# Second attention: two heads interleaved value by value in the bias, probability and skewed tiles

## The chip, the cores and the metric

The kernel runs on one core of a Trainium2 chip. The metric is the time of one execution on the device in microseconds. Before the change it is 3653.9 us (median of 3 runs, 3652.88 to 3654.82).

## The reference

Two transformer layers, each an attention and a feed-forward part with a layer norm behind each. The change touches the attention of the second layer alone. Its input has 2 x 2048 tokens of 256 features, 16 heads of 16:

```python
rel = jnp.tril(idx[:, None] - idx[None, :])
rk = embk[rel]
rv = embv[rel]
att = jnp.einsum('bhtd,bhsd->bhts', q, k) * scale + jnp.einsum('bhtd,tsd->bhts', q, rk)
att = jnp.where(causal[None, None], att, -jnp.inf)
att = jax.nn.softmax(att, axis=-1)
y = jnp.einsum('bhts,bhsd->bhtd', att, v) + jnp.einsum('bhts,tsd->bhtd', att, rv)
```

The tables `embk` and `embv` have 256 rows, and a distance past the last row takes the last row. So for each query only a band of 256 keys next to the diagonal has a bias of its own, and of the values likewise.

## The kernel before

The second attention (`relative_attention_stage`, prefix `f_`) works in 32 units: a quad of 4 heads, a batch and a block of 512 queries, that is 4 tiles (t) of 128 queries. For each tile:

- L820, L952: two matmuls per pair of heads give the query's product with the reversed table (256 positions). VectorE copies a pair (512 columns) from its bank into the bias tile `RB` (128 x 4 heads x 256). There are 256 copies.
- L707: SyncE stores `RB` to the DRAM buffer `RS` (pitch 512 per head), between pads that hold -1e30 and 0.
- L716: SyncE loads it back into `BD` (128 x 4 x 384), each partition starting one value earlier than the one before. This skew turns positions into keys.
- L832, L962: the band's scores come from TensorE; one VectorE instruction per head (512 in all) adds the bias in place in `BD` and takes the maximum.
- L908: ACT applies the exponential in place in `BD`, one instruction per head with that head's maximum as bias (512 in all).
- L724, L733: SyncE stores the band's probabilities to the DRAM buffer `PS` and loads them back skewed the other way, into `REL` (128 x 4 x 256).
- L864: TensorE transposes 128 x 128 pieces of `BD` and `REL` into the bank `pST`; in the trace's names (moving operand first, then stationary) the tile is the stationary operand, loaded as weights, and the identity is the moving one. ACT copies the result to `PT` (L919), and L877 multiplies it with the values.
- L826, L956, L852, L922: the keys that lie further off than the band take no bias; they have scores for the maximum, and again transposed for the exponential.

Everything of one unit is prepared while the unit before is multiplied out. The order on each engine is written out by hand: `period_items` lists the score and bias items of the coming units, and they are spread over the key steps of the present one, three places to a step. SyncE issues all DMAs of the stage from one queue in a fixed order (from the loads of `REL` over the stores of probabilities and biases to the skewed loads), each behind the semaphore of what it needs. Buffers: 4 of `RB`, 8 of `BD`, 4 of `REL`, 3 banks for scores.

At the stage's start SyncE loads small tables, queries and keys, then issues 11 pads (L749 to L753, from `BD`'s last buffer), then the table `ES` in 6 transfers, and behind that the values; the first bias items wait for `ES`.

Of the kernel before, what the change touches and what calls it, by code (L numbers as in the profile page):

```python
# [586 lines left out]
def relative_attention_stage(nc, sem, pre, ident, AO, QKS, VS, RS, PS, src, finished):  # L587
# [64 lines left out]
    with ExitStack() as c:  # L652
# [6 lines left out]
        RB = [sb(f"RB{i}", [P, QUAD, MAXPOS]) for i in range(RBS)]  # L659
        BD = [sb(f"BD{i}", [P, QUAD, BAND]) for i in range(8)]  # L660
        REL = [sb(f"REL{i}", [P, QUAD, MAXPOS]) for i in range(4)]
# [10 lines left out]
        PAD = BD[7]  # L672
        pS = [ps(f"pS{i}", [P, 512]) for i in range(BANKS)]
# [5 lines left out]
        def _(sp):  # L679
# [22 lines left out]
            def store_bias(u, t):  # L702
                g = 4 * u + t
                sp.wait_ge(item_taken, number[("r", u, t, 1)] + 1)
                if g >= 4:
                    sp.wait_ge(r_loaded[(g - 4) % 8], 16 * ((g - 4) // 8 + 1))
                sp.dma_start(RS[g % 4, :, :, P:P + MAXPOS], RB[g % RBS][:, :, :]).then_inc(r_stored[g % 4], 16)  # L707

            def load_bias(u, t):
                g = 4 * u + t  # L710
                sp.wait_ge(r_stored[g % 4], 16 * (g // 4 + 1))
                if u >= 2:
                    sp.wait_ge(st_ready, 2 * (last_band[u - 2] + 1))
                skew = bass.AP(tensor=RS.tensor, offset=(g % 4) * P * QUAD * RPITCH + P - 1,
                               ap=[[QUAD * RPITCH - 1, P], [RPITCH, QUAD], [1, BAND]])
                sp.dma_start(BD[g % 8][:, :, :], skew).then_inc(r_loaded[g % 8], 16)  # L716

            def store_probs(u, t):
                g = 4 * u + t
                sp.wait_ge(pb_done, 4 * (g + 1))  # L720
                if slot_before[g] is not None:
                    h = slot_before[g]
                    sp.wait_ge(p_loaded[h % 4], 16 * (h // 4 + 1))
                sp.dma_start(PS[ps_slot[g], :, :, band_cols(u, t)], BD[g % 8][:, :, band_cols(u, t)]).then_inc(p_stored[g % 4], 16)  # L724

            def load_rel(u, t):
                g = 4 * u + t
                sp.wait_ge(p_stored[g % 4], 16 * (g // 4 + 1))
                if u:
                    sp.wait_ge(st_ready, 2 * (last_step[u - 1] + 1))  # L730
                skew = bass.AP(tensor=PS.tensor, offset=ps_slot[g] * P * QUAD * BAND + 1,
                               ap=[[QUAD * BAND + 1, P], [BAND, QUAD], [1, MAXPOS]])
                sp.dma_start(REL[g % 4][:, :, :], skew).then_inc(p_loaded[g % 4], 16)  # L733
# [14 lines left out]
            for s in range(RS_SLOTS):  # L748
                sp.dma_start(RS[s, :, :, P + MAXPOS:RPITCH], PAD[:, :, 0:P]).then_inc(pads, 16)  # L749
                sp.dma_start(RS[s, :, :, 0:P], PAD[:, :, P:2 * P]).then_inc(pads, 16)  # L750
            for s in range(2):
                sp.dma_start(PS[s, :, :, 0:P], PAD[:, :, P:2 * P]).then_inc(pads, 16)
            sp.dma_start(PS[0, :, :, P:2 * P], PAD[:, :, P:2 * P]).then_inc(pads, 16)  # L753
# [38 lines left out]
        def _(pool):  # L792
            for n, (t, value) in enumerate(((PAD[:, :, 0:P], BIG), (PAD[:, :, P:2 * P], 0.0), (KS[0][SROWS:SROWS + 2, :, :], 1.0),
# [8 lines left out]
        def _(pe):  # L802
# [39 lines left out]
            def scores(s, hh):  # L842
# [6 lines left out]
                for h in (2 * hh, 2 * hh + 1):  # L849
# [3 lines left out]
                    for t in range(lo, f0):  # L853
                        g = 4 * u + t
                        if kind == "rel":
                            if hh == 0 and h == 0 and j == 0:
                                pe.wait_ge(p_loaded[g % 4], 16 * (g // 4 + 1))
                            part = REL[g % 4][:, h, j * P:(j + 1) * P]
                        else:
# [3 lines left out]
                            part = BD[g % 8][:, h, c0:c0 + P]  # L863
# [32 lines left out]
        def _(act):  # L896
# [6 lines left out]
            def probs(u, t):  # L903
                g = 4 * u + t
                act.wait_ge(max_ready, g + 1)
                for h in range(QUAD):
                    part = BD[g % 8][:, h, band_cols(u, t)]
# [22 lines left out]
        def _(dve):  # L930
# [13 lines left out]
            def do_item(item):  # L944
# [4 lines left out]
                if kind == "r":  # L949
                    if g >= RBS and k == 0:  # L950
                        dve.wait_ge(r_stored[g % 4], 16 * (g // 4))
                    nc.vector.tensor_copy(RB[g % RBS][:, 2 * k:2 * k + 2, :], bank[:, :].rearrange("p (h j) -> p h j", h=2)).then_inc(item_taken, 1)  # L952
# [4 lines left out]
                elif kind == "b":  # L957
# [3 lines left out]
                    part = BD[g % 8][:, k, cols]  # L961
# [783 lines left out]
def build(nc, a, out):  # L1745

    with ExitStack() as ctx:
# [17 lines left out]
        with nc.sbuf_tensor("X", [P, TILES, C], F32) as X:  # L1765
# [6 lines left out]
            with ExitStack() as weights:  # L1772
                wt, fetch = {}, []
                for name, shape, d in (("BC", [P, C], spread(a["L0_attn_proj_b"])), ("WP", [P, 2, C], halves(a["L0_proj_wT"])),
# [12 lines left out]
                                 dram("RS", (RS_SLOTS, P, QUAD, RPITCH)), dram("PS", (PS_SLOTS, P, QUAD, BAND)),  # L1787
# [60 lines left out]
```

## Time and profile before

| | |
|---|---|
| median of 3 runs | 3653.9 us |
| the profiled execution | 3649.88 us |
| its span, first to last instruction | 3648.1 us |
| mean granted TensorE clock | 0.957 |
| TensorE busy (matmul) | 3168.5 us, 87% |
| VectorE busy | 2651.3 us, 73% |
| ACT busy | 2312.3 us, 63% |
| GpSimd busy | 239.7 us, 7% |
| DMA packets, bytes | 339,860, 468.05 MB |
| second attention | about 2002 to 3410 us |

Busy time is summed over the whole span, and the stages have different limits, so the stage of the change is read by itself. A busy TensorE is not TensorE at its peak: matmuls are pipelined, and the durations of two that follow one another overlap. A row of waits names the engine and line that waited, what released it, the time in all, how often and the longest. A row of a group of instructions gives line, engine, operation, output and inputs, count, busy time, mean ns of one, and the idle time before them with its releasers.

### The profile page before, as it was taken

The numbers are of one execution on the slowest core, as the hardware profiler recorded it, in microseconds if no ns is written. First come the engines' busy times: TensorE is split into PE (matmuls) and PEld (weight loads), VectorE is DVE, ScalarE is ACT, GpSimd is POOL, SyncE is SP. The second block draws the span as 40 slices with busy tenths as digits, with TensorE's granted clock in tenths as the row PEclk, the third lists the DMA queues.
The fourth block names the chain that finished last, engine by engine and source line by source line (L and its number), as shares of the span: only waits on it lengthen the run. The fifth ranks groups of instructions, "written<-read, shape, count | busy, mean of one in ns | idle before, by whom it ended". The sixth has DMA issues, their size and how long they took to land. (4 is left out here: it accounts for less than half of the span.)

```text
span 3648.1 us, 54987 instructions
## 1 busy us (share of the span) xinstructions
PE 3168.5 (87%) x19282; PEld 1291.3 (35%) x19282; DVE 2651.3 (73%) x5246; ACT 2312.3 (63%) x4147; POOL 239.7 (7%) x629
## 2 busy tenths in 40 slices
PE   9689999999999999997786498999898989989866
PEld 6312222222222222225564144444434444444422
DVE  7788888888888888844554496867768696867323
ACT  3157777777777777783333167677676767676544
POOL 0120000000000000004443100000000000000021
PEclk9789999999999999999999599999999999999989
DMA  5520101010101010000223897888878797976101
GB/s 186 159 64 10 39 10 38 10 38 10 39 10 38 10 39 10 6 1 12 70 73 125 259 306 252 269 278 278 270 263 289 241 321 234 304 251 212 53 12 46
DMA packets 339860, 468.05 MB, mean 128 GB/s; under 512 B 28208, under 2 KB 315024, under 8 KB 336528
## 3 DMA queue, kind: packets, MB, share of 16 engines
q1 hardware_dynamic: 339024, 463.10, 39.0%
q8 instruction: 152, 2.49, 0.3%
q10 hardware_dynamic: 576, 1.57, 0.2%
q14 instruction: 108, 0.88, 0.1%
HBM read 249.31 MB, written 214.70 MB: 127 GB/s over the span
## 5 line engine op out<-in xcount | busy, mean ns | idle before, releaser
L533 DVE TENSOR_REDUCE b_MX<-b_pS 128x2 f32<-128x1024 f32 x1024 | 1201.9, 1220 | 183.6 <-PE b_pS L452 183.6
L516 ACT ACTIVATE b_PT<-b_pST 128x512 f32<-128x512 f32 x2048 | 1063.7, 603 | 418.4 <-PE b_pST L471 418.4
L471 PE MATMUL b_pST<-b_QS,b_KS 98*128 98x512 bf16 (+1 forms) x2048 | 622.3, 386 | 6.7 <-ACT b_PT L516 6.3
L483 PE MATMUL b_pO<-b_PT,b_V 128*32 128x512 f32 x4096 | 546.4, 605 | 0.1
L956 DVE TENSOR_REDUCE f_MX<-f_pS 128x1 f32<-128x512 f32 (+3 forms) x896 | 472.4, 582 | 96.5 <-PE f_pS L826 94.1
L919 ACT ACTIVATE f_PT<-f_pST 128x768 f32<-128x768 f32 (+3 forms) x480 | 339.8, 718 | 303.8 <-PE f_pST L864 301.1
L922 ACT ACTIVATE f_PT<-f_pST 128x1024 f32<-128x1024 f32 (+2 forms) x448 | 371.1, 865 | 83.1 <-PE f_pST L852 81.8
L452 PE MATMUL b_pS<-b_KS,b_QS 64*128 64x512 bf16 x2048 | 332.9, 394 | 52.0 <-DVE b_MX L533 31.9
L471 PEld LDWEIGHTS b_pST<-b_QS,b_KS 98*128 98x128 bf16 (+1 forms) x2048 | 157.6, 97 | 618.9 <-ACT b_PT L516 529.5
L962 DVE CUSTOM_DVE_ANT_0 f_BD<-f_pS,f_BD 128x384 f32<-128x384 f32 (+2 forms) x512 | 256.3, 529 | 144.6 <-PE f_pS L832 122.9
L826 PE MATMUL f_pS<-f_KS,f_QS 96*128 96x512 bf16 (+3 forms) x896 | 279.2, 354 | 57.9 <-DVE f_RB L952 29.5
L877 PE MATMUL f_pO<-f_PT,f_V 128*32 128x512 f32 (+3 forms) x2560 | 304.2, 548 | 0.0
L908 ACT ACTIVATE f_BD<-f_BD,f_MR 128x384 f32<-128x384 f32 (+2 forms) x512 | 261.6, 589 | 54.5 <-DVE f_MR L969 54.5
L852 PE MATMUL f_pST<-f_QS,f_KS 98*128 98x512 bf16 (+3 forms) x896 | 257.1, 346 | 16.8 <-ACT f_PT L922 15.2
L864 PE MATMUL f_pST<-ident,f_BD 128*128 128x128 f32 x1440 | 242.3, 280 | 17.1 <-ACT f_BD L908 17.1
L952 DVE COPY f_RB<-f_pS 128x512 f32<-128x512 f32 x256 | 166.9, 685 | 67.0 <-PE f_pS L820 64.9
L452 PEld LDWEIGHTS b_pS<-b_KS,b_QS 64*128 64x128 bf16 x2048 | 93.8, 93 | 342.3 <-issue 196.1
L864 PEld LDWEIGHTS f_pST<-ident,f_BD 128*128 128x128 f32 x1440 | 175.3, 146 | 57.7 <-ACT f_BD L908 21.7
L826 PEld LDWEIGHTS f_pS<-f_KS,f_QS 96*128 96x128 bf16 x896 | 81.8, 98 | 258.5 <-DVE f_MX L956 152.6
L832 PE MATMUL f_pS<-f_KS,f_QS 96*128 96x384 bf16 (+2 forms) x512 | 149.6, 329 | 22.4 <-DVE f_MX L962 17.0
L864 PE MATMUL f_pST<-ident,f_REL 128*128 128x128 f32 x1024 | 134.9, 276 | 5.5 <-DMA f_REL<-PS 5.5
L864 PEld LDWEIGHTS f_pST<-ident,f_REL 128*128 128x128 f32 x1024 | 116.6, 141 | 23.5 <-ACT f_PT L922 6.7
(192 smaller groups left out, 2828.3 us busy)
## 6 DMA issues: line engine op xcount, KB each, us to landing
f_BD<-RS SPq DMA_DIRECT2D x128, 768.0 KB, 5.2
PS<-f_BD SPq DMA_DIRECT2D x112, 768.0 KB, 5.4
RS<-f_RB SPq DMA_DIRECT2D x128, 512.0 KB, 6.1
f_REL<-PS SPq DMA_DIRECT2D x128, 512.0 KB, 8.5
QKS<-a_PARTS SPq DMA_DIRECT2D x32, 384.0 KB, 4.4
b_QS<-QKS SPq DMA_DIRECT2D x384, 32.0 KB, 2.1
QKS<-m_PARTS SPq DMA_DIRECT2D x32, 384.0 KB, 4.4
f_QS<-QKS SPq DMA_DIRECT2D x192, 64.0 KB, 5.5
```

Of the source, the lines that this page charges most:

```text
L452: ins = nc.tensor.matmul(bank[:, e, :], QS[u % 4][rows, h, t * P:(t + 1) * P], KS[pair % 2][rows, h, chunk * BLK:(chunk + 1) * BLK], start ...
L471: nc.tensor.matmul(pST[n % ST_BANKS][:, :], KS[u // UNITS % 2][rows, h, j * P:(j + 1) * P], QS[u % 4][rows, h, :], start=True, stop=True). ...
L483: ins = nc.tensor.matmul(pO[DP * h:DP * (h + 1), :], V[pair % 2][:, j, DP * h:DP * (h + 1)], PT[s % PTS][:, h, :], start=(j == 0), stop=(j ...
L516: nc.scalar.activation(PT[s % PTS][:, h, :], pST[(QUAD * s + h) % ST_BANKS][:, :], ACT.Exp).then_inc(exp_done, 1)
L533: nc.vector.tensor_reduce(part, bank[:, :, :], AX_X, ALU.max).then_inc(item_taken, 1)
L826: ins = nc.tensor.matmul(bank[:, 0:hi - lo], q_of(h), KS[pair % 2][0:SROWS, h, lo:hi], start=True, stop=True)
L864: ins = nc.tensor.transpose(out[:, t * P:(t + 1) * P], part, ident[:, :])
L877: ins = nc.tensor.matmul(pO[DP * h:DP * (h + 1), lo * P:BLK], w, PT[s % PTS][:, h, lo * P:BLK], start=(s == first_step[u]), stop=(s == las ...
L908: nc.scalar.activation(part, part, ACT.Exp, bias=MR[u % 2][:, h, t:t + 1]).then_inc(pb_done, 1)
L919: nc.scalar.activation(PT[s % PTS][:, 2 * hh:2 * hh + 2, cols], pST[hh][:, :, cols], ACT.Copy).then_inc(exp_done, 1)
L922: nc.scalar.activation(PT[s % PTS][:, 2 * hh:2 * hh + 2, cols], pST[hh][:, :, cols], ACT.Exp).then_inc(exp_done, 1)
L956: nc.vector.tensor_reduce(MX[g % 2][:, h, 3 - cc:4 - cc], bank[:, 0:width], AX_X, ALU.max).then_inc(item_taken, 1)
```

## The change

Two heads of a quad are interleaved value by value: where a partition's row held head 0, 1, 2, 3 one behind the other, it now holds values of heads 0 and 1 in turn, then values of heads 2 and 3 in turn. The tiles `RB`, `BD` and `REL` and the DRAM buffers `RS` and `PS` take that layout, with the same bytes. DMAs see 2 rows of double length per partition instead of 4 (`flat`), and the skew steps two values per partition instead of one. The engines see one head as every second value (`of_head`): the bias copy writes with a step of two, and the add-and-maximum, the exponential and the transposes' weight loads read, and the first two also write, with a step of two values. Instruction counts, their order and the semaphores are as before.

```diff
@@ -656,9 +656,9 @@
         QS = [sb(f"QS{i}", [SROWS + 2, QUAD, BLK], BF16) for i in range(4)]
         V = [sb(f"V{i}", [P, BT, QUAD * DP]) for i in range(2)]
         PT = [sb(f"PT{i}", [P, QUAD, BLK]) for i in range(PTS)]
-        RB = [sb(f"RB{i}", [P, QUAD, MAXPOS]) for i in range(RBS)]
-        BD = [sb(f"BD{i}", [P, QUAD, BAND]) for i in range(8)]
-        REL = [sb(f"REL{i}", [P, QUAD, MAXPOS]) for i in range(4)]
+        RB = [sb(f"RB{i}", [P, 2, MAXPOS, 2]) for i in range(RBS)]
+        BD = [sb(f"BD{i}", [P, 2, BAND, 2]) for i in range(8)]
+        REL = [sb(f"REL{i}", [P, 2, MAXPOS, 2]) for i in range(4)]
         OT = [sb(f"OT{i}", [P, BLK]) for i in range(2)]
         MX = [sb(f"MX{i}", [P, QUAD, 5]) for i in range(2)]
         NEG, NHI, NLO = sb("NEG", [P, QUAD]), sb("NHI", [P, QUAD], BF16), sb("NLO", [P, QUAD], BF16)
@@ -670,6 +670,8 @@
         ET = [PT[0][0:D, i, 0:P].bitcast(BF16) for i in range(3)]
         EREST = PT[1][0:D, 0, 0:MAXPOS]
         PAD = BD[7]
+        of_head = lambda t, h, cols: t[:, h // 2, cols, h % 2]
+        flat = lambda t: t.rearrange("p a c e -> p a (c e)")
         pS = [ps(f"pS{i}", [P, 512]) for i in range(BANKS)]
         pST = [ps(f"pST{i}", [P, 2, 512]) for i in range(2)]
         pO = ps("pO", [P, 512])
@@ -704,16 +706,16 @@
                 sp.wait_ge(item_taken, number[("r", u, t, 1)] + 1)
                 if g >= 4:
                     sp.wait_ge(r_loaded[(g - 4) % 8], 16 * ((g - 4) // 8 + 1))
-                sp.dma_start(RS[g % 4, :, :, P:P + MAXPOS], RB[g % RBS][:, :, :]).then_inc(r_stored[g % 4], 16)
+                sp.dma_start(flat(RS[g % 4, :, :, P:P + MAXPOS, :]), flat(RB[g % RBS][:, :, :, :])).then_inc(r_stored[g % 4], 16)
 
             def load_bias(u, t):
                 g = 4 * u + t
                 sp.wait_ge(r_stored[g % 4], 16 * (g // 4 + 1))
                 if u >= 2:
                     sp.wait_ge(st_ready, 2 * (last_band[u - 2] + 1))
-                skew = bass.AP(tensor=RS.tensor, offset=(g % 4) * P * QUAD * RPITCH + P - 1,
-                               ap=[[QUAD * RPITCH - 1, P], [RPITCH, QUAD], [1, BAND]])
-                sp.dma_start(BD[g % 8][:, :, :], skew).then_inc(r_loaded[g % 8], 16)
+                skew = bass.AP(tensor=RS.tensor, offset=(g % 4) * P * QUAD * RPITCH + 2 * (P - 1),
+                               ap=[[QUAD * RPITCH - 2, P], [2 * RPITCH, 2], [1, 2 * BAND]])
+                sp.dma_start(flat(BD[g % 8][:, :, :, :]), skew).then_inc(r_loaded[g % 8], 16)
 
             def store_probs(u, t):
                 g = 4 * u + t
@@ -721,16 +723,16 @@
                 if slot_before[g] is not None:
                     h = slot_before[g]
                     sp.wait_ge(p_loaded[h % 4], 16 * (h // 4 + 1))
-                sp.dma_start(PS[ps_slot[g], :, :, band_cols(u, t)], BD[g % 8][:, :, band_cols(u, t)]).then_inc(p_stored[g % 4], 16)
+                sp.dma_start(flat(PS[ps_slot[g], :, :, band_cols(u, t), :]), flat(BD[g % 8][:, :, band_cols(u, t), :])).then_inc(p_stored[g % 4], 16)
 
             def load_rel(u, t):
                 g = 4 * u + t
                 sp.wait_ge(p_stored[g % 4], 16 * (g // 4 + 1))
                 if u:
                     sp.wait_ge(st_ready, 2 * (last_step[u - 1] + 1))
-                skew = bass.AP(tensor=PS.tensor, offset=ps_slot[g] * P * QUAD * BAND + 1,
-                               ap=[[QUAD * BAND + 1, P], [BAND, QUAD], [1, MAXPOS]])
-                sp.dma_start(REL[g % 4][:, :, :], skew).then_inc(p_loaded[g % 4], 16)
+                skew = bass.AP(tensor=PS.tensor, offset=ps_slot[g] * P * QUAD * BAND + 2,
+                               ap=[[QUAD * BAND + 2, P], [2 * BAND, 2], [1, 2 * MAXPOS]])
+                sp.dma_start(flat(REL[g % 4][:, :, :, :]), skew).then_inc(p_loaded[g % 4], 16)
 
             def store_rows(u):
                 sp.wait_ge(item_taken, number[("m", u, 0, 0)] + 1)
@@ -746,11 +748,11 @@
             load_keys(0)
             sp.wait_ge(set_up, 2)
             for s in range(RS_SLOTS):
-                sp.dma_start(RS[s, :, :, P + MAXPOS:RPITCH], PAD[:, :, 0:P]).then_inc(pads, 16)
-                sp.dma_start(RS[s, :, :, 0:P], PAD[:, :, P:2 * P]).then_inc(pads, 16)
+                sp.dma_start(flat(RS[s, :, :, P + MAXPOS:RPITCH, :]), flat(PAD[:, :, 0:P, :])).then_inc(pads, 16)
+                sp.dma_start(flat(RS[s, :, :, 0:P, :]), flat(PAD[:, :, P:2 * P, :])).then_inc(pads, 16)
             for s in range(2):
-                sp.dma_start(PS[s, :, :, 0:P], PAD[:, :, P:2 * P]).then_inc(pads, 16)
-            sp.dma_start(PS[0, :, :, P:2 * P], PAD[:, :, P:2 * P]).then_inc(pads, 16)
+                sp.dma_start(flat(PS[s, :, :, 0:P, :]), flat(PAD[:, :, P:2 * P, :])).then_inc(pads, 16)
+            sp.dma_start(flat(PS[0, :, :, P:2 * P, :]), flat(PAD[:, :, P:2 * P, :])).then_inc(pads, 16)
             sp.wait_ge(set_up, 10)
             for g in range(len(SPLIT_K)):
                 sp.dma_start(ES[stack_rows(g), :], ET[SPLIT_K[g]]).then_inc(stacked, 16)
@@ -790,7 +792,7 @@
 
         @block.gpsimd
         def _(pool):
-            for n, (t, value) in enumerate(((PAD[:, :, 0:P], BIG), (PAD[:, :, P:2 * P], 0.0), (KS[0][SROWS:SROWS + 2, :, :], 1.0),
+            for n, (t, value) in enumerate(((PAD[:, :, 0:P, :], BIG), (PAD[:, :, P:2 * P, :], 0.0), (KS[0][SROWS:SROWS + 2, :, :], 1.0),
                                             (KS[1][SROWS:SROWS + 2, :, :], 1.0), (EVR[:, :, :], 0.0))):
                 if n:
                     pool.wait_ge(set_up, n)
@@ -855,12 +857,12 @@
                         if kind == "rel":
                             if hh == 0 and h == 0 and j == 0:
                                 pe.wait_ge(p_loaded[g % 4], 16 * (g // 4 + 1))
-                            part = REL[g % 4][:, h, j * P:(j + 1) * P]
+                            part = of_head(REL[g % 4], h, slice(j * P, (j + 1) * P))
                         else:
                             if h == 0:
                                 pe.wait_ge(pb_done, 4 * (g + 1))
                             c0 = BAND - P * (tile_in(u, t) - j + 1)
-                            part = BD[g % 8][:, h, c0:c0 + P]
+                            part = of_head(BD[g % 8], h, slice(c0, c0 + P))
                         ins = nc.tensor.transpose(out[:, t * P:(t + 1) * P], part, ident[:, :])
                 ins.then_inc(st_ready, 1)
 
@@ -904,7 +906,7 @@
                 g = 4 * u + t
                 act.wait_ge(max_ready, g + 1)
                 for h in range(QUAD):
-                    part = BD[g % 8][:, h, band_cols(u, t)]
+                    part = of_head(BD[g % 8], h, band_cols(u, t))
                     nc.scalar.activation(part, part, ACT.Exp, bias=MR[u % 2][:, h, t:t + 1]).then_inc(pb_done, 1)
 
             for t in range(4):
@@ -949,7 +951,7 @@
                 if kind == "r":
                     if g >= RBS and k == 0:
                         dve.wait_ge(r_stored[g % 4], 16 * (g // 4))
-                    nc.vector.tensor_copy(RB[g % RBS][:, 2 * k:2 * k + 2, :], bank[:, :].rearrange("p (h j) -> p h j", h=2)).then_inc(item_taken, 1)
+                    nc.vector.tensor_copy(RB[g % RBS][:, k, :, :].rearrange("p j e -> p e j"), bank[:, :].rearrange("p (e j) -> p e j", e=2)).then_inc(item_taken, 1)
                 elif kind == "s":
                     h, cc = k
                     width = min(512, (tile_in(u, t) - 2) * P - cc * 512)
@@ -958,7 +960,7 @@
                     cols, far = band_cols(u, t), far_chunks(u, t)
                     if k == 0:
                         dve.wait_ge(r_loaded[g % 8], 16 * (g // 8 + 1))
-                    part = BD[g % 8][:, k, cols]
+                    part = of_head(BD[g % 8], k, cols)
                     nc.vector.tensor_tensor_reduce(part, bank[:, 0:P * band_tiles(u, t)], part, 1.0, -3.0e38,
                                                    ALU.add, ALU.max, MX[g % 2][:, k, 4:5]).then_inc(item_taken, 1)
                     if k == QUAD - 1:
@@ -1784,7 +1786,7 @@
                 middle_stage(nc, sem, "m_", ident, X, AO, wt, fetched, QKS1, VS1, XK)
         finished = [semaphores[name] for name in semaphores if name[:2] == "b_"]
         relative_attention_stage(nc, sem, "f_", ident, AO, QKS1, VS1,
-                                 dram("RS", (RS_SLOTS, P, QUAD, RPITCH)), dram("PS", (PS_SLOTS, P, QUAD, BAND)),
+                                 dram("RS", (RS_SLOTS, P, 2, RPITCH, 2)), dram("PS", (PS_SLOTS, P, 2, BAND, 2)),
                                  dict(ek=a["L1_attn_embk"], ev=a["L1_attn_embv"], ek_rev=a["L1_ek_rev"], ev_rev=a["L1_ev_rev"]), finished)
         cleared += finished
         with nc.sbuf_tensor("Y", [P, TILES, C], F32) as Y:
```

## Rows read from the trace of the kernel before

**Rows 1.** Stretches of the stage: window, length, busy us by engine, clock, DMA share, GB/s.

```profile
2002.00:2031.00 29.00, 0.88 (x4) 0.33 (x5) 1.90 (x6) 1.20 (x1) 14.96 (x5) 0.50 0.67 186
2031.00:2055.00 24.00, 9.10 (x32) 2.74 (x30) 10.83 (x39) 2.98 (x8) 0.00 (x0) 0.50 0.76 244
2055.00:2095.00 40.00, 24.94 (x126) 13.04 (x126) 26.37 (x88) 14.04 (x26) 0.00 (x0) 0.71 0.89 287
2110.00:3300.00 1190.00, 1074.29 (x7572) 522.84 (x7570) 895.77 (x2517) 840.52 (x1313) 0.00 (x0) 0.98 0.84 274
```

**Rows 2.** Waits from 2110 to 3300 us: engine, line, releaser, us, times, longest.

```profile
PE f_pS L826 <- DVE f_RB L952: 26.3, 52, 1.0
...
PE f_pS L835 <- DVE f_MR L969: 24.8, 21, 1.6
...
PE f_pST L864 <- ACT f_BD L908: 14.6, 14, 1.2
```

**Rows 3.** Waits from 1990 to 2110 us, the fill, that a DMA ended.

```profile
DVE f_BD L962 <- DMA f_BD<-RS: 17.1, 5, 5.3
...
PE f_pS L820 <- DMA f_ES<-f_PT: 12.6, 1, 12.6
...
PE f_pST L864 <- DMA f_REL<-PS: 5.5, 4, 1.7
```

**Rows 4.** SyncE's DMA queue, 2015.3 to 2025.4 us: packets, MB, share of 16 engines.

```profile
q1 hardware_dynamic: 4199, 2.89, 108.5%
```

**Rows 5.** The same queue from 2110 to 3300 us, the steady part.

```profile
q1 hardware_dynamic: 223608, 324.82, 83.5%
```

**Rows 6.** The same queue over the whole span, from the page.

```profile
q1 hardware_dynamic: 339024, 463.10, 39.0%
```

**Rows 7.** VectorE's groups by shape: strided ones at L279, contiguous ones else.

```profile
L962 DVE CUSTOM_DVE_ANT_0 f_BD<-f_pS,f_BD 128x384 f32<-128x384 f32 x448 | 233.9, 554 | 87.3 <-PE f_pS L832 75.9 <-DMA f_BD<-RS 6.8
L952 DVE COPY f_RB<-f_pS 128x512 f32<-128x512 f32 x256 | 166.9, 685 | 67.0 <-PE f_pS L820 64.9 <-issue 0.5
...
L1434 DVE TENSOR_TENSOR X<-m_pA,X 128x256 f32<-128x256 f32 x32 | 13.6, 423 | 21.2 <-PE m_pA L1258 21.2
...
L279 DVE TENSOR_TENSOR a_QKR<-a_T 128x256 f32<-128x256 f32 x32 | 13.4, 418 | 0.0
```

**Rows 8.** ACT's in-place exponentials at L908 by width.

```profile
L908 ACT ACTIVATE f_BD<-f_BD,f_MR 128x384 f32<-128x384 f32 x448 | 237.8, 609 | 8.4 <-DVE f_MR L969 8.4
...
L908 ACT ACTIVATE f_BD<-f_BD,f_MR 128x256 f32<-128x256 f32 x32 | 13.7, 520 | 5.9 <-DVE f_MR L969 5.9
...
L908 ACT ACTIVATE f_BD<-f_BD,f_MR 128x128 f32<-128x128 f32 x32 | 10.1, 389 | 40.2 <-DVE f_MR L969 40.2
```

**Rows 9.** TensorE's weight loads (PEld) and matmuls by shape, within the stage.

```profile
L864 PEld LDWEIGHTS f_pST<-ident,f_BD 128*128 128x128 f32 x1440 | 175.3, 146 | 57.7 <-ACT f_BD L908 21.7 <-ACT f_PT L919 13.2 <-issue 2.7
...
L852 PE MATMUL f_pST<-f_QS,f_KS 98*128 98x128 bf16 x128 | 29.7, 232 | 0.0
...
L835 PE MATMUL f_pS<-ident,f_MR 128*16 128x128 f32 x32 | 8.7, 272 | 30.9 <-DVE f_MR L969 30.1
...
L835 PEld LDWEIGHTS f_pS<-ident,f_MR 128*16 128x16 f32 x32 | 2.8, 87 | 43.9 <-DVE f_MX L962 43.9
```

**Rows 10.** Timeline: eight relative transposes in a row, start us, length us.

```profile
2522.12 0.86 PEld L864 LDWEIGHTS f_pST<-ident,f_REL 128*128 128x128 f32 x8
...
2522.17 1.04 PE L864 MATMUL f_pST<-ident,f_REL 128*128 128x128 f32 x8
```

**Rows 11.** Timeline of the fill: first pad, table, first bias store, first bias tile.

```profile
2015.32 0.60 SPq L749 DMA_DIRECT2D RS<-f_BD  x1
...
2025.45 4.06 SPq L756 DMA_DIRECT2D f_ES<-f_PT  x6
...
2032.73 0.57 SPq L707 DMA_DIRECT2D RS<-f_RB  x1
...
2041.57 0.29 DVE L962 CUSTOM_DVE_ANT_0 f_BD<-f_pS,f_BD 128x128 f32<-128x128 f32 x1 [5.33 <-DMA f_BD<-RS]
```

## The prediction

> **What bounds the kernel now.** I read the page first: the second attention (prefix f_) runs from about 2002 to 3410 us, and only there does the diff touch anything. Then the table of stretches for that stage. [rows 1] From 2110 to 3300 us TensorE is busy 1074 of 1190 us, ACT 841, VectorE 896, and the DMA engines 84% of the time; before 2095 TensorE is mostly idle (0.9 of 29 us, 9.1 of 24 us, 24.9 of 40 us) while the DMAs run at 67% to 89%. So the stage has two parts: a fill of about 90 us in which transfers set the pace, and a steady part in which they look busy but need not matter.
>
> Whether they matter is read from the waits. In the steady part TensorE's own waits are for VectorE (a bank not yet taken) and for ACT [rows 2], and no row of that answer names a DMA as releaser, for any compute engine. In the fill DMAs are named: VectorE waits 17.1 us in 5 places for the bias tile, TensorE 12.6 us once for the relative key table, and 5.5 us in 4 places for the first relative tiles. [rows 3] These are about 35 us in which a faster transfer can be seen at all; a stage average of 84% busy says nothing of that.
>
> **Part 1, DMA rows twice as long.** Bytes are the same. Per transfer of a bias store, bias load or relative load, 512 rows (128 partitions by 4 heads) become 256. There are 128 of each, so 3 x 128 x 256 = 98,304 packets go. The wide probability stores (112) move 1536 values per partition that are one run on both sides, before and after, so I expect no change; the 16 narrow ones and the 11 pads lose 256 each, 6,912. Together 105,000 of the 339,024 packets of the SyncE queue. [rows 6]
>
> What is a packet worth? In the stretch of the pads, 4199 packets of 688 bytes (2.89 MB / 4199) took 108.5% of 16 engines over 10.1 us, 41.8 ns each. [rows 4] In the steady part 223,608 packets of 1453 bytes took 83.5% over 1190 us, 71.1 ns each. [rows 5] The line through both has 0.038 ns per byte and 15.4 ns that do not depend on the length. It is an estimate from means, and I keep 5 ns and 25 ns as its bounds. In the steady part about 88,000 packets go: 88,000 x 15.4 / 16 = 85 us of DMA time in 1190, so the share falls from 0.84 to about 0.76. On the path this is worth nothing, because nothing there waits for a DMA.
>
> In the fill it is worth something. First stretch: SyncE issues 11 pads from 2015.32 to 2025.45, then the table's six small transfers, and TensorE starts when they land. [rows 11] The DMA engines are saturated there [rows 4], so 2,816 packets fewer save 2816 x 15.4 / 16 = 2.7 us. Second stretch: three bias stores and three loads follow one another (the first store is issued at 2032.73, VectorE gets the tile at 2041.57 [rows 11]); 16 packets per engine fewer save 0.25 us each, 1.5 us for six. Third stretch, to 2095: of the remaining waits (the last bias waits, the four relative tiles) about four transfers are in series, 1 us. Sum 5.2 us. VectorE's and TensorE's own work fills part of the time between, so I take 4 us. By the bounds of 5 and 25 ns it is 1 to 8 us.
>
> **Part 2, VectorE on strided tiles.** Three kinds of instruction now step 8 bytes from value to value: 256 bias copies (written strided, 685 ns), 512 add-and-maximum instructions (one operand and the output strided, 554 ns at 384 columns). The trace has this stride already: the rotation at L279 reads two operands and writes one, all with a step of two f32, and takes 418 ns for 256 columns, as against 423 ns for a contiguous 256-column operation at L1434. [rows 7] Cost: zero, with -5 and +5 ns per instruction as bounds, 768 x 5 = 4 us, not all on the path.
>
> **Part 3, ACT on strided tiles.** 512 exponentials are read and written in place with the new step. No row shows ACT at a step of two. The present ones take 389, 520 and 609 ns for 128, 256 and 384 columns [rows 8], so 0.86 ns per column. Bounds: nothing, or one more such time per column, 330 ns x 448 + 220 x 32 + 110 x 32 = 158 us of ACT time. ACT has 349 idle us in the steady part [rows 1], and TensorE's waits for this exponential are 14.6 us [rows 2]; even the high end would be partly hidden, and I put it at 60 us on the path. I take zero: the nearest rows are VectorE's, another engine with a similar rate per column, and they show no loss.
>
> **Part 4, TensorE's weight loads.** The 1440 band and 1024 relative transposes load the strided tile as the stationary operand; the moving one is the identity, unchanged. A 128-column f32 load takes 146 ns, a 16-column one 87 [rows 9], so (146 - 87) / 112 = 0.53 ns per column, 67 ns for 128. Nothing in the trace loads weights with a step. Bounds: zero, or 67 ns more for each. What hides it: eight transposes in a row take 1.04 us on the matmul side and their loads 0.86 us, [rows 10] so the matmuls are (1.04 - 0.27) / 7 = 0.11 us apart, and a moving f32 of 128 columns takes 272 ns where bf16 takes 232 [rows 9]. That reads as a matmul stream of about 110 ns behind which a 67 ns load runs. I take zero here as well, again because the only strided rows of the trace [rows 7] show none, and keep the high end as a rival.
>
> The Trainium skill (SBUF — State Buffer, Specifications) says that SBUF works in 16-byte lines and that full bandwidth wants at least two hits per line. A step of 8 bytes leaves exactly two f32 on a line where there were four; by that rule parts 2 to 4 cost nothing, which VectorE's rows bear out and no row shows for ACT or TensorE. A second rule of the Trainium skill (TensorE: Matmul & The Clock Gate, The mechanism, in Part 3) speaks against the change: a weight load overlaps matmuls in flight only if it targets other rows of the array. All transposes here use all rows, so by that rule any lengthening of a load would be paid in full; the two rows of the eight transposes lean the other way, but do not settle it.
>
> **Sum.** 3649.9 us for the profiled execution (span 3648.1) - 4 = 3645.9. The median of the runs shown is 3653.9, 4.0 above that execution, so 3649.9; I say 3650.
>
> **Rivals.** (a) Slower: strided weight loads become the bound. If a load takes twice 67 ns, those inside a run of transposes pass from 110 to 134 ns. Runs: 4 heads x (8 units x 4 + 24 units x 6) = 704 for the band and 128 for the relative tiles, 832 together; 1632 inner ones x 24 = 39 us, 832 first ones x 67 = 56 us, 95 us in all, time 3745. It decides from a load of 110 ns on for the inner ones; at one and a half times only the first ones pay, 832 x 33 = 28 us, time 3678. Without any overlap 2464 x 67 = 165 us, 3815. For it: TensorE is 90% busy, so nothing absorbs it, and a load takes in two f32 per ns, faster than any engine that the trace shows with a step. Against it: [rows 7]. (b) Slower: ACT pays for the step, +60 us, 3710; VectorE could fall in the same way, against its rows. (c) Faster by more than 0.2%: the fill is more DMA-bound than my sum. If all three stretches shorten at 25 ns per packet (8 us), and SyncE's issue of the pads, 10.1 us for 11, shortens with the row count by another 3 us, the gain is 11 us, 3643. For it: the DMA share in the pads' stretch; against it: latencies that do not depend on rows make up most of a 3 to 6 us round. (d) The rows are not doubled in the queue (packet count stays near 339,000): no change, 3654.
>
> **How the numbers follow.** 0.2% is 7.3 us, about what a measurement of this kernel can tell from no change. Chances: my forecast, with (d) at 0.04 in it, 0.59 within that bound; (c) 0.19; (a) 0.13, (b) and the rest on VectorE 0.09, together 0.22 slower. The range begins at 3642, just past (c), and ends at 3680, just past the mild form of (a); full (a) and (b), about 0.13, and the far side of (c) are left out. The forecast's own range is 3646 to 3655.
>
> **What would show it.** Right: about 234,000 packets on the SyncE queue and a DMA share of 0.74 to 0.80 from 2110 to 3300 us; L962, L952 and L908 within 2% of their durations; L864's weight loads still at 140 to 146 ns and eight transposes in 1.04 us; the stage's first matmul of L820 and the relative transposes some 2 to 5 us earlier, and then the same pace to the end. Wrong: L864's loads or spacing longer, ACT waits at L919 grown, or a steady part that shortens, which would mean that some wait there ended in a DMA that the releasers do not name.

## The result, and the profile after

The changed kernel takes 3672.0 us (median of 5 runs, 3667.7 to 3673.9) against 3653.9 us for the kernel before in the same session (5 runs, 3650.1 to 3657.8). The ratio is 1.0041, 95% interval 1.0023 to 1.0059: slower by 0.4%, that is by 18 us between the medians and by 15 (8 to 22) from the ratio. The forecast was 3650 us; the time is inside its range, on the side of rival (a). The profiled execution took 3672.5 us, its span is 3670.7. Line numbers after are those before plus 2.

All of it is in the second attention. I measure that stage from its first table load to its last output, in the timeline of before, then of after:

```profile
2001.91 0.37 SPq L741 DMA_DIRECT2D f_EK<-L_ek_rev  x1
...
3408.55 0.42 DVE L983 TENSOR_TENSOR AO<-f_pS,f_REC 128x256 f32<-128x256 f32 x1
```

```profile
1999.22 0.37 SPq L743 DMA_DIRECT2D f_EK<-L_ek_rev  x1
...
3431.62 0.42 DVE L985 TENSOR_TENSOR AO<-f_pS,f_REC 128x256 f32<-128x256 f32 x1
```

1406.6 us before, 1432.4 after, 25.8 longer. This stage length is the measure of every experiment below, because runs of one kernel scatter by 10 us and more for reasons outside the stage: in four of the profiles below (e2, e4 twice, e10) TensorE's granted clock is 0.5 for 14 to 17 us of the first attention, at about 245 us, and the stage then begins 8 to 15 us later.

Did the rows double? The page's queue row of after, the same queue from 2110 to 3300 us, and the table of that stretch (columns as in [rows 1]):

```profile
q1 hardware_dynamic: 233808, 463.10, 36.7%
```

```profile
q1 hardware_dynamic: 128598, 317.10, 76.4%
```

```profile
2110.00:3300.00 1190.00, 1078.15 (x7436) 550.97 (x7435) 878.64 (x2454) 842.13 (x1287) 0.00 (x0) 0.99 0.77 268
```

They did: 105,216 packets fewer for the same bytes [rows 6], and the DMA engines fell from 84% to 77% busy. In the same 1190 us, though, the chip got through less: 7436 matmuls where there were 7572 [rows 1], with TensorE just as busy and its weight loads 28 us busier. Groups of after by shape (busy us, then mean ns of one; they answer to [rows 7 to 9]):

```profile
L910 ACT ACTIVATE f_BD<-f_BD,f_MR 128x384 f32<-128x384 f32 x448 | 252.5, 646 | 8.1 <-DVE f_MR L971 8.1
L964 DVE CUSTOM_DVE_ANT_0 f_BD<-f_pS,f_BD 128x384 f32<-128x384 f32 x448 | 235.0, 558 | 91.9 <-PE f_pS L834 81.7 <-DMA f_BD<-RS 7.1
L866 PEld LDWEIGHTS f_pST<-ident,f_BD 128*128 128x128 f32 x1440 | 222.6, 205 | 55.8 <-ACT f_BD L910 21.9 <-ACT f_PT L921 14.0 <-issue 2.7
L954 DVE COPY f_RB<-f_pS 128x512 f32<-128x512 f32 x256 | 168.4, 693 | 70.2 <-PE f_pS L822 69.0 <-issue 0.5
...
L866 PEld LDWEIGHTS f_pST<-ident,f_REL 128*128 128x128 f32 x1024 | 136.0, 207 | 20.0 <-ACT f_PT L924 6.7 <-DMA f_REL<-PS 3.9 <-issue 2.2
```

Against [rows 7 to 9], VectorE pays under 1.2% (554 to 558, 685 to 693 ns), ACT 6% (609 to 646), and a weight load 40% (146 to 205). The pace of the transposes shows what that does to TensorE. The eight relative transposes of [rows 10], after:

```profile
2528.86 1.07 PEld L866 LDWEIGHTS f_pST<-ident,f_REL 128*128 128x128 f32 x8
2529.02 1.11 PE L866 MATMUL f_pST<-ident,f_REL 128*128 128x128 f32 x8
```

And heads that have one query-key matmul of 128 columns and three band transposes, on TensorE before and after:

```profile
2542.37 0.22 PE L852 MATMUL f_pST<-f_QS,f_KS 98*128 98x128 bf16 x1
2542.43 0.49 PE L864 MATMUL f_pST<-ident,f_BD 128*128 128x128 f32 x3
2542.76 0.22 PE L852 MATMUL f_pST<-f_QS,f_KS 98*128 98x128 bf16 x1
```

```profile
2598.70 0.22 PE L854 MATMUL f_pST<-f_QS,f_KS 98*128 98x128 bf16 x1
2598.76 0.57 PE L866 MATMUL f_pST<-ident,f_BD 128*128 128x128 f32 x3
2599.17 0.22 PE L854 MATMUL f_pST<-f_QS,f_KS 98*128 98x128 bf16 x1
```

A run of eight grows from 1.04 to 1.11 us, 10 ns for each of seven gaps. A head with three grows from 0.39 to 0.47 us, start to start. Both are far less than three or eight times 60 ns.

The fill, as in [rows 3] and [rows 11]: waits of after that a DMA ended, 1990 to 2110 us, and its timeline:

```profile
DVE f_BD L964 <- DMA f_BD<-RS: 16.9, 5, 5.1
...
PE f_pS L822 <- DMA f_ES<-f_PT: 11.1, 1, 11.1
PE f_pST L866 <- DMA f_REL<-PS: 5.0, 4, 1.9
```

```profile
2012.65 0.60 SPq L751 DMA_DIRECT2D RS<-f_BD  x1
...
2028.53 0.57 SPq L709 DMA_DIRECT2D RS<-f_RB  x1
...
2037.09 0.29 DVE L964 CUSTOM_DVE_ANT_0 f_BD<-f_pS,f_BD 128x128 f32<-128x128 f32 x1 [5.05 <-DMA f_BD<-RS]
```

From the first pad to the first bias tile 24.4 us instead of 26.3; the round from bias store to tile 8.6 instead of 8.8. The waits shrink by 2.2 us together.

### The profile page after: what moved, and what is told of

It reads as the page before. It is cut to its first block and busy times, and to the rows that moved or that the text cites. A ratio compares the mean times of both kernels' runs of the same rounds, so it can differ in the third digit from the quotient of the medians.

```text
span 3670.7 us, 54831 instructions
## 1 busy us (share of the span) xinstructions
PE 3165.2 (86%) x19126; PEld 1335.7 (36%) x19282; DVE 2656.4 (72%) x5246; ACT 2329.2 (63%) x4147; POOL 238.6 (7%) x629
## 3 DMA queue, kind: packets, MB, share of 16 engines
q1 hardware_dynamic: 233808, 463.10, 36.7%
## 5 line engine op out<-in xcount | busy, mean ns | idle before, releaser
L471 PE MATMUL b_pST<-b_QS,b_KS 98*128 98x512 bf16 (+1 forms) x1900 | 575.2, 385 | 7.3 <-ACT b_PT L516 7.0
L828 PE MATMUL f_pS<-f_KS,f_QS 96*128 96x512 bf16 (+3 forms) x896 | 276.8, 352 | 55.6 <-DVE f_RB L954 27.3
L910 ACT ACTIVATE f_BD<-f_BD,f_MR 128x384 f32<-128x384 f32 (+2 forms) x512 | 277.4, 624 | 52.3 <-DVE f_MR L971 52.3
L866 PE MATMUL f_pST<-ident,f_BD 128*128 128x128 f32 x1440 | 262.5, 294 | 18.6 <-ACT f_BD L910 18.6
L866 PEld LDWEIGHTS f_pST<-ident,f_BD 128*128 128x128 f32 x1440 | 222.6, 205 | 55.8 <-ACT f_BD L910 21.9
L866 PE MATMUL f_pST<-ident,f_REL 128*128 128x128 f32 x1024 | 146.3, 287 | 5.0 <-DMA f_REL<-PS 5.0
L866 PEld LDWEIGHTS f_pST<-ident,f_REL 128*128 128x128 f32 x1024 | 136.0, 207 | 20.0 <-ACT f_PT L924 6.7
```

The source lines that it names most:

```text
L471: nc.tensor.matmul(pST[n % ST_BANKS][:, :], KS[u // UNITS % 2][rows, h, j * P:(j + 1) * P], QS[u % 4][rows, h, :], start=True, stop=True). ...
L828: ins = nc.tensor.matmul(bank[:, 0:hi - lo], q_of(h), KS[pair % 2][0:SROWS, h, lo:hi], start=True, stop=True)
L866: ins = nc.tensor.transpose(out[:, t * P:(t + 1) * P], part, ident[:, :])
L910: nc.scalar.activation(part, part, ACT.Exp, bias=MR[u % 2][:, h, t:t + 1]).then_inc(pb_done, 1)
```

## The experiments

Three theories stood at the start, under the letters that the expectations use. L: the stepped weight loads make the stage longer. E: ACT's exponentials do, at 37 ns each. D: VectorE's stepped instructions do. Beside them stood what the longer DMA rows are worth alone. The stage length is always from one profile; ratios are of times, with 95% intervals, against the kernel before on the same chip.

The last column gives something else in which the profiles differ: the time, from 108 us behind the stage's start to its end, in which the trace's clock record shows a granted TensorE clock of 0.5 (1.2 of 2.4 GHz). In the first profiles of before and after it is 41.0 us each. In that time TensorE is slower: in before, 36.6 us of it are steps from one matmul's start to the next that take 25.2 us at the full clock (the means of the same pairs of instructions). So a microsecond there costs some 0.3 us of stage, an estimate, and the profiles differ by up to 27 of them, about 8 us.

| run | what steps by two | rows | ratio | stage, us | loads (band, relative), ns | exponential, ns | at half clock, us |
|---|---|---|---|---|---|---|---|
| before, again | nothing | short | 0.9996 [0.9982, 1.0010] | 1407.7 | 146, 142 | 608 | 37.5 |
| after, again | all | long | 1.0052 [1.0037, 1.0067] | 1428.2 | 205, 207 | 646 | 44.4 |
| e1 | VectorE, ACT | long | 0.9987 [0.9972, 1.0002] | 1410.1 | 146, 142 | 645 | 46.7 |
| e2 | loads | short | 1.0055 [1.0035, 1.0075] | 1425.4 | 204, 207 | 608 | 27.3 |
| e3 | VectorE, loads | long | 1.0049 [1.0029, 1.0068] | 1424.5 | 204, 207 | 608 | 34.1 |
| e4 | nothing | long | 0.9967 [0.9953, 0.9982] | 1407.0 | 146, 142 | 608 | 41.0 |
| e4 again | nothing | long | 0.9987 [0.9972, 1.0002] | 1404.0 | 145, 142 | 608 | 41.0 |
| e5 | ACT | short | 1.0019 [1.0001, 1.0037] | 1410.5 | 145, 141 | 644 | 30.7 |
| e7 | loads, by four | short | 1.0064 [1.0040, 1.0088] | 1437.4 | 207, 208 | 608 | 54.6 |
| e9 | relative loads | short | 1.0021 [1.0002, 1.0040] | 1414.7 | 145, 207 | 608 | 30.7 |
| e10 | band loads | short | 1.0053 [1.0036, 1.0070] | 1430.4 | 205, 141 | 608 | 47.8 |
| e12 | first band loads | short | 1.0030 [1.0015, 1.0045] | 1417.5 | 158, 142 | 608 | 44.4 |

**The changed kernel again**, unedited, to have it on the chip of the first experiments.

> The changed kernel itself, run again beside the kernel before and the next three on one chip. Theory L (strided weight loads of L866 take 0.06 us longer and lengthen TensorE's sequence) and theory E (ACT's strided exponentials, 646 instead of 609 ns at 384 columns, are what the unit waits for) both expect 14 to 24 us over the kernel before, about 3668 to 3678 us.

Stage 1428.2 us: with the 1432.4 above, two profiles of one kernel differ by 4.

**e1, the step taken out of the weight loads alone.**

```
+        run = lambda t, h, end, n: flat(t)[:, h // 2, end - n:end]
...
-                            part = of_head(REL[g % 4], h, slice(j * P, (j + 1) * P))
+                            part = run(REL[g % 4][:, :, :, :], h, MAXPOS * (h % 2) + (j + 1) * P, P)
...
-                            part = of_head(BD[g % 8], h, slice(c0, c0 + P))
+                            part = run(BD[g % 8][:, :, :, :], h, 2 * BAND - P * (band_tiles(u, t) * (h % 2) + tile_in(u, t) - j), P)
```

Besides, the transposes here read other columns than the attention needs, and in e1 and e4 the pads hold -30 instead of -1e30; e2, the counterpart, leaves the pads as they are.

> The changed kernel with the transposes' weight loads alone put back to 128 contiguous values; bias copy, add-and-maximum and exponential keep the step of two, the DMA rows stay long. (The transposes read the wrong values of the tile, and the masked bias is -30 instead of -1e30.) Theory L: the loss goes, weight loads back at 140 to 146 ns, 3645 to 3656 us, 0 to 6 us under the kernel before from the shorter fill at best. Theory E: the loss stays, 10 to 20 us over the kernel before, 3664 to 3674 us. Theory D (VectorE's strided instructions, +4 and +8 ns each, lengthen the items): as E, 3664 to 3674 us.

```profile
2000.16 0.37 SPq L744 DMA_DIRECT2D f_EK<-L_ek_rev  x1
...
3410.30 0.42 DVE L986 TENSOR_TENSOR AO<-f_pS,f_REC 128x256 f32<-128x256 f32 x1
```

The stage goes from 1428.2 to 1410.1 us (18 less; 22 less than the first profile of after), the median from 3675.4 to 3654.1 on one chip. The groups of e1:

```profile
L911 ACT ACTIVATE f_BD<-f_BD,f_MR 128x384 f32<-128x384 f32 x448 | 252.1, 645 | 8.6 <-DVE f_MR L972 8.6
L867 PEld LDWEIGHTS f_pST<-ident,f_BD 128*128 128x128 f32 x1440 | 175.0, 146 | 62.1 <-ACT f_BD L911 25.1 <-ACT f_PT L922 14.0 <-issue 2.9
```

ACT is as slow as in the changed kernel, VectorE still steps, the loads are as quick as before, and the loss is gone. That is theory L; E and D expected the loss to stay.

**e2, the step put into the weight loads alone, in the kernel before.**

```
+        steps_of = lambda t: t.rearrange("p h c -> p (h c)").rearrange("p (a c e) -> p a c e", a=2, e=2)
+        of_head = lambda t, h, cols: steps_of(t)[:, h // 2, cols, h % 2]
...
-                            part = REL[g % 4][:, h, j * P:(j + 1) * P]
+                            part = of_head(REL[g % 4][:, :, :], h, slice(j * P, (j + 1) * P))
...
-                            part = BD[g % 8][:, h, c0:c0 + P]
+                            part = of_head(BD[g % 8][:, :, :], h, slice(c0, c0 + P))
```

> The kernel before with the transposes' weight loads alone reading every second value (of the old tiles, so wrong values). Layout, DMAs, VectorE and ACT as before. Theory L: weight loads at 203 to 207 ns, eight relative transposes in 1.11 us instead of 1.04, and 16 to 28 us over the kernel before, 3670 to 3682 us. Theories E and D: no change, within 4 us of the kernel before.

```profile
2014.65 0.37 SPq L743 DMA_DIRECT2D f_EK<-L_ek_rev  x1
...
3440.08 0.42 DVE L985 TENSOR_TENSOR AO<-f_pS,f_REC 128x256 f32<-128x256 f32 x1
```

```profile
L866 PEld LDWEIGHTS f_pST<-ident,f_BD 128*128 128x128 f32 x1440 | 221.7, 204 | 52.1 <-ACT f_BD L910 20.3 <-ACT f_PT L921 13.7 <-issue 1.8
```

Nothing else of the change is in it, the exponentials take 608 ns, and the stage is 18.8 us longer, the ratio 1.0055. With 13.7 us less at half the clock than before, 18.8 is rather some 23. Put in or taken out, the loads carry nearly all of the loss.

**e3 and e5, ACT's step, taken out of the changed kernel and put into the one before.**

```
-                    part = of_head(BD[g % 8], h, band_cols(u, t))
+                    part = run(BD[g % 8][:, :, :, :], h, 2 * BAND - P * band_tiles(u, t) * (h % 2), P * band_tiles(u, t))
...
-                    part = BD[g % 8][:, h, band_cols(u, t)]
+                    part = of_head(BD[g % 8][:, :, :], h, band_cols(u, t))
```

> The changed kernel with ACT's exponentials alone on contiguous runs (the wrong values of the pair's run, each still done once). Theory L expects the loss to stay: weight loads at 203 to 207 ns, exponentials back at 609 ns, 1 to 4 us less than the changed kernel, 10 to 18 us over the kernel before. Theory E: the loss goes, within 4 us of the kernel before.

> The kernel before with ACT's exponentials alone at a step of two (on the old tiles, so wrong values). Exponentials at 646 ns at 384 columns, 16 us more ACT work in all. Theory L: nearly all of it hidden, 0 to 4 us over the kernel before. Theory E: 10 to 16 us over.

The group of e5:

```profile
L910 ACT ACTIVATE f_BD<-f_BD,f_MR 128x384 f32<-128x384 f32 x448 | 251.8, 644 | 8.8 <-DVE f_MR L971 8.8
```

512 exponentials at up to 35 ns more are 17 us of ACT time (448 x 35 + 32 x 21 + 32 x 12 ns). Of that the stage shows 3.9 us put in (1406.6 to 1410.5; some 7 with the 10 us less at half the clock), and 3.7 to 7.9 taken out (against the two profiles of after). The ratio of e5, 1.0019, is 7 us, with an interval that nearly reaches 1. Part of it lands in the 64 runs of six band transposes, which wait for exponentials on their way: from their first to their last start they take 0.60 us in e5 and 0.55 before, 0.70 in the changed kernel and 0.62 in e3 (medians), 3 to 5 us in all. ACT's share is a few us, and two profiles of one kernel differ by as much, so it is not settled further.

**e4, the long rows alone**: VectorE, ACT and TensorE all read and write contiguous columns of the interleaved tiles. The edits are those of e1 and e3, the same for the add-and-maximum, and the bias copy:

```
-                    nc.vector.tensor_copy(RB[g % RBS][:, k, :, :].rearrange("p j e -> p e j"), bank[:, :].rearrange("p (e j) -> p e j", e=2)).then_inc(item_taken, 1)
+                    nc.vector.tensor_copy(flat(RB[g % RBS][:, :, :, :])[:, k, :], bank[:, :]).then_inc(item_taken, 1)
```

> The changed kernel with every engine on contiguous runs of the new tiles, so that only the DMA rows of double length are left of the change (values mixed between the two heads of a pair, masked bias -30). Theories L, E and D: 1 to 5 us under the kernel before, 3649 to 3653 us, the fill's gain of 1.5 us and no more. A rival R (the longer rows or what they displace in the DMA queues cost time themselves): 5 us or more over the kernel before.

> The kernel with the long DMA rows alone, once more (every engine on contiguous runs, values mixed, masked bias -30): its ratio of 0.9967 (12 us) is more than its profile shows, where the stage from the first table's issue to the last output is 1407.1 us against 1406.7 before. If the rows gain only in the fill: ratio 0.998 to 1.000 and a stage of 1403 to 1408 us. If the rows gain in the steady part too (theory S, something there waits for a DMA that the releasers do not name): ratio 0.995 to 0.998, and the stage 1395 to 1400 us.

The DMA engines as in the changed kernel (e4, the stretch from 2110 to 3300 us):

```profile
2110.00:3300.00 1190.00, 1073.03 (x7566) 522.71 (x7566) 894.17 (x2512) 841.06 (x1310) 0.00 (x0) 0.98 0.78 273
```

They went from 84% to 78% busy and the matmuls done stay at 7566, where there were 7572 [rows 1]. The stage is 1407.0 and 1404.0 us, within 3 us of before, all three with 41.0 us at half the clock. The medians say 7 us faster in both runs, the ratios 12 and 5 us, and only the first interval leaves out 1. So the long rows are worth nothing that shows in the steady part and a few us in all; a better figure the runs don't give.

**e7, a step of four instead of two**, to see whether the load pays by its step.

```
+        steps_of = lambda t: t.rearrange("p h c -> p (h c)").rearrange("p (a c e) -> p a c e", a=1, e=4)
+        of_head = lambda t, h, cols: steps_of(t)[:, h // 4, cols, h % 4]
```

> The kernel before with the transposes' weight loads reading every fourth value instead of every one (wrong values). If a load's time goes with the number of values that it finds on one stretch of memory, it is stretched again: about 330 ns (140 + 3 x 63), transposes 0.24 us apart, and some 200 us over the kernel before. If a step of any size costs the same, 205 ns and 16 to 28 us over, as with a step of two.

```profile
L866 PEld LDWEIGHTS f_pST<-ident,f_BD 128*128 128x128 f32 x1440 | 223.9, 207 | 54.5 <-ACT f_BD L910 20.0 <-ACT f_PT L921 14.0 <-issue 3.8
```

207 ns against 204: of the two outcomes set down it is the second, a step of four costs a load what a step of two does. By the ratio the kernel is 23 us slower than before, inside the 16 to 28 set down for that outcome, and not to be told from e2. By the stage it is 30.8 us, 12 more than e2; e7 has 27 us more at half the clock, about 8 of the 12, and 2.0 us of a wait that comes up with e10 below.

**e9 and e10, each kind of load alone** (the two edits of e2, one in each).

> The kernel before, with only the 1024 weight loads of the relative tiles taking their 128 columns at a step of two f32 (other columns than the reference's, so other values). Theory L (a stepped load takes about 60 ns longer; it costs about 8 ns where it stands inside a run of transposes and about 60 ns where it is the first behind a 128-column matmul): 896 of the 1024 are inner, 896 x 8 = 7 us, and the 128 first ones stand behind a longer run here, so 7 to 9 us of stage, from 1406.7 to about 1415, 3661. Rival F (each stepped load pays its full lengthening): 1024 x 60 = 61 us, 3715. Rival Q (the cost of the loads is a matter of the band's share alone, by its short runs): 0 to 2 us.

> The kernel before, with only the 1440 weight loads of the band taking their 128 columns at a step of two f32 (other columns than the reference's, so other values). Theory L: 128 first loads behind a 128-column matmul x 60 = 7.7 us, about 928 inner ones x 8 = 7.4 us, the rest hidden behind longer matmuls: 15 us of stage, to about 1422, 3669. Rival F: 1440 x 60 = 86 us, 3740. Rival Q: nearly all of the 19 us that both kinds of load cost together, 3673.

The relative loads cost 8.1 us of stage, as theory L had it. The band's cost 23.8, more than the 15 expected. In e10's steady part TensorE has a wait that before, after and e2 don't have (columns as in [rows 2]):

```profile
PE f_pST L854 <- DMA f_QS<-f_MT: 5.8, 3, 2.4
```

It is for the small transfers that bring a unit's maxima. In these three places SyncE issues them 9 to 11 us after the maxima are ready, where the median is 0.7 us. Without the wait 18 us, and e9 and e10 then add up to 26, while both at once (e2) cost 18.8. Most of the difference goes with the clock: at 0.3 us for each microsecond, and 41.0 as in before, e9 becomes 11, e10 without its wait 16 and e2 23. The 4 us that are left are as much as two profiles of one kernel differ by. Three of e10's stretches at half the clock begin within 1 us of such a wait's end, so a late transfer can cost more than its wait.

**The kernel before, once more.**

> The kernel before, unchanged, to see how far the length of the second attention scatters from one profile to the next. If differences of 3 to 5 us between stages mean anything, this stage is 1404 to 1410 us long (1406.7 in the profile shown); a stage further off would make the experiments on ACT's step unreadable.

Stage 1407.7 us against 1406.6 (with 2.5 us of waits for the maxima in it): it repeats to about 1 us here, and to 4 in the changed kernel.

**e12, only the first band load behind a head's own matmul.**

```
+                            part = of_head(BD[g % 8][:, :, :], h, slice(c0, c0 + P)) if t == lo and f0 < 4 else BD[g % 8][:, h, c0:c0 + P]
```

> The kernel before, with a step of two f32 only in those band loads that come first behind a head's own query-key matmul: 320 of 2464 (other columns than the reference's, so other values). 128 of them stand behind a matmul of 128 columns, 96 behind one of 256 and 96 behind one of 384. Theory L as I sized it (a first load behind 128 columns pays its 60 ns, behind more columns it is hidden, and an inner one pays 8 ns): 128 x 60 = 7.7 us of stage, 1406.7 to about 1414, time 3661; a run of three transposes of L864 goes from 0.49 to about 0.55 us. Rival I (the array is fed by a stream of loads, and only several stepped loads in a row run late): one stepped load among contiguous ones is hidden, 0 to 2 us, 3655, the run of three stays at 0.49 to 0.50 us. Rival F (every stepped load pays its lengthening): 320 x 60 = 19 us, 3673, and then nearly all of the loss is in these 320 loads.

The heads with three transposes, in e12 and then in e10, on TensorE:

```profile
2712.44 0.22 PE L854 MATMUL f_pST<-f_QS,f_KS 98*128 98x128 bf16 x1
2712.50 0.55 PE L866 MATMUL f_pST<-ident,f_BD 128*128 128x128 f32 x3
2712.88 0.22 PE L854 MATMUL f_pST<-f_QS,f_KS 98*128 98x128 bf16 x1
```

```profile
2513.42 0.22 PE L854 MATMUL f_pST<-f_QS,f_KS 98*128 98x128 bf16 x1
2513.48 0.57 PE L866 MATMUL f_pST<-ident,f_BD 128*128 128x128 f32 x3
2513.89 0.22 PE L854 MATMUL f_pST<-f_QS,f_KS 98*128 98x128 bf16 x1
```

Start to start 0.39 us with no stepped load, 0.44 with the first one stepped, 0.47 with all three, which are also the medians of the 72 such heads in each trace. So a first load behind a matmul of 128 columns costs about 50 ns and an inner one about 15. Heads with 256 columns and two transposes start 0.33 us apart before and 0.34 in e12, those with 384 and one 0.28 in both (medians): there the step of the first load is hidden. The stage is 10.9 us longer, of which 128 x 0.05 = 6.4 are these loads; e12 too waits for the maxima:

```profile
PE f_pST L854 <- DMA f_QS<-f_MT: 7.5, 4, 2.9
```

Rival I falls by the spacing, rival F by the heads in which the step stays hidden; the size, with that wait in it, is not a clean 7.7.

No kernel here computes the attention and beats the kernel before. What one could gain if all engines saw contiguous columns is read from e4: 0.1 and 0.3% by its two ratios, 0.5% at the far end of the intervals.

## Why the prediction was wrong

**Part 1 (DMA rows): right.** 233,808 packets where it said about 234,000, a share of 0.77 where it said 0.76, nothing on the path in the steady part. The fill gave about 2 us in the profile where it said 4, within its bounds of 1 to 8. The 15.4 ns for a packet was too much: e4, with all but the same bytes from 2110 to 3300 us, has 130,942 packets where there were 223,608, and the queue's share is 78.1% where it was 83.5%: 0.054 x 1190 x 16 / 92,666 is some 11 ns for each packet saved, an estimate.

**Part 2 (VectorE): right** for the 384-column instructions, +4 ns within bounds of 5. The 256 copies pay 8, outside those bounds, but that is 2 us of VectorE time in all, and with VectorE still stepping (e1) the loss was gone.

**Part 3 (ACT): a small miss.** "I take zero: the nearest rows are VectorE's, another engine with a similar rate per column, and they show no loss." ACT pays 37 ns of 609. That is 17 to 18 us of ACT time, mostly hidden, some 4 to 7 us on the path.

**Part 4 (weight loads): the step that failed.** "I take zero here as well, again because the only strided rows of the trace [rows 7] show none, and keep the high end as a rival." The load took 205 ns instead of 146, 59 more, close to the high end of 67. The rows taken were another engine's, and on the path the term of zero measured 18 to 22 us (e1, e2). The rule of the Trainium skill that was set beside them (SBUF — State Buffer, Specifications: full bandwidth from two hits per 16-byte line) does not hold for these loads: a step of 8 bytes costs 59 ns, one of 16 bytes (e7) 61. What the prediction itself had for rival (a) was the better argument: no engine that the trace shows with a step takes in values as fast as a weight load.

**Rival (a) had the mechanism and the wrong price.** It said 95 us for a load that takes 67 ns more; the loads cost about 20. Two of its terms were off. The first: "those inside a run of transposes pass from 110 to 134 ns"; they pass from 109 to 118 ((1.11 - 0.287) / 7, the last matmul's 287 ns taken off), and by the loads' own row from 103 to 123 ((1.07 - 0.207) / 7). A load of 207 ns comes every 123, as one of 141 came every 103 before [rows 10], so loads overlap one another, and the mean ns of one is a latency and not the pace. The second: 832 first loads at the full lengthening. Only the 128 behind a matmul of 128 columns pay (e12), about 50 ns each. The rest stand behind 256 or 384 columns, or are the second head's in a run that goes on. The mild form of (a), 3678 us, came within 6 us of the time by another sum (832 first loads at 33 ns, no inner ones): luck.

By the timelines: 128 heads of three x 0.08 us, 128 runs of eight x 0.07, 64 of six x 0.07, 64 of four x 0.03, 160 of two x 0.02 are 28.8 us (the counts from the order in the code, the gains from the medians of the runs in the timelines of before and e2). The stage lost 18 to 22 to the loads. Two things in e2's trace close most of that gap: TensorE's waits behind the first 108 us of the stage fall from 116.2 us before to 111.6, which takes 28.8 down to 24, and its shorter time at half the clock is worth 4, which takes 18.8 up to 23. This is a balance of estimates, not an experiment.

The other rule of the Trainium skill that was cited (TensorE: Matmul & The Clock Gate, The mechanism, Part 3: a load overlaps only a matmul on other rows of the array) would make 2464 x 60 ns = 148 us of it; the runs show 20, so here it does not hold either, as the rows of the eight transposes had already said.

**The chances** followed from zero in part 4. With 0.13 for (a) at a price of 95 us, a mild loss such as the 18 us that came had hardly any weight, though the range held it.

## What to carry to other kernels

Before an interleave that lengthens DMA rows, look at which engines will read the tile with a step, and take each engine's price from its own rows; VectorE's say nothing for TensorE's loads. On a TensorE-bound path, price a longer load by the spacing of starts in the timeline, first and inner ones apart, and not by its mean duration. Before two profiles are compared to a few us, compare their time at the lower clock. A DMA share of 84% that no wait ends in is worth nothing when it falls to 77%.

## What the runs showed that was not expected

- A 128-column f32 weight load takes 146 ns contiguous, 205 at a step of two and 207 at a step of four.
- In-place exponentials on ACT with a step of two f32: 646 ns for 609 (384 columns), 547 for 520 (256), 402 for 389 (128); VectorE under 1.2%.
- With short rows TensorE waits for the small transfer of the maxima in five of eight profiles, 19.7 us in all (7.5 at most); with long rows in one of six, 0.6 us. That the longer rows cure it is likely and was not tested by itself.
- From one profile of this stage to another the time at half the clock ranges from 27 to 55 us, at some 0.3 us of stage for each, which is as much as several of the differences that the experiments look for.
